# A decoder layer with top-k self attention: exact search in a loop, verdict on GpSimd worked out from the sums, two steps of TensorE reordered

### What does this kernel compute?

```
x: 4 x 512 x 256, ctx: 4 x 512 x 192; 16 heads of 64
dots = (q @ k.T) * 256**-0.5                  # self attention
thresh = top_k(dots, 51)[-1]                  # per row of 512
dots = where(dots >= thresh, dots, -max)
x = layernorm(x + softmax(dots) @ relu(v) @ W_out + b_out)
x = layernorm(x + cross_attention(x, ctx))    # plain softmax
x = layernorm(x + moe(x))                     # 8 experts, the best 2 of each token
```

### Which lines change?

The exact search works in a hardware loop on a copy of the tile, and `check` runs it for all four tiles of a group when one row of the group is not sound; only the smallest of the four sums is written and read. GpSimd takes over the first two steps of `pick` (the place, and the comparison with the 16 places) and finds from the place itself whether it lies within the 16, so `judge` starts from the sums of the below step and not from `found`. TensorE sums the flags after the first half of the self scores, and the transposing of x1 with its wait stands after `turn_self(p, 1)` and the projections of that turn; ScalarE's copies of it move along.

```diff
-                found = ss("found", [P, RING, 2, GT])
+                found = ss("found", [P, RING, GT])
...
-                best = ss("best", [P, ROUNDS, 8])
+                best = ss("best", [P, 8])
...
@@ -472,16 +473,25 @@
             def judge(g):
 
                 j = g % RING
-                alone(pool, found_ready, g + 1)
+                pool.wait_ge(below_step, 4 * GT * g + 10)
+                TS(place[:], cut_sum[:, j, :], 1.0 / CUT, float(K_TOP - 1), ALU.mult, ALU.add).then_inc(ok_step, 1)
                 TS(p_tmp[:, 4, :], cut_sum[:, j, :], 2.0 / CUT, float(T), ALU.mult, ALU.add).then_inc(ok_step, 1)
-                pool.wait_ge(ok_step, 3 * g + 1)
+                pool.wait_ge(ok_step, 5 * g + 1)
+                TT(picked[:, 0], places[:], place[:].rearrange("p (n o) -> p n o", o=1).to_broadcast([P, GT, WINDOW]),
+                   ALU.subtract).then_inc(apart_ready, 1)
+                pool.wait_ge(apart_ready, g + 1)
+                TS(picked[:, 0], picked[:, 0], 0.0, None, ALU.is_equal).then_inc(pick_ready, 1)
+                TS(p_tmp[:, 6, :], place[:], 0.0, WINDOW - 1.0, ALU.max, ALU.min).then_inc(ok_step, 1)
+                pool.wait_ge(ok_step, 5 * g + 3)
                 TT(p_tmp[:, 5, :], p_tmp[:, 4, :], sides[:, j, 2, :], ALU.add).then_inc(ok_step, 1)
-                alone(pool, ok_step, 3 * g + 2)
-                TS(p_tmp[:, 4, :], p_tmp[:, 5, :], 0.0, None, ALU.is_equal).then_inc(ok_step, 1)
-                pool.wait_ge(ok_step, 3 * g + 3)
+                TT(p_tmp[:, 7, :], p_tmp[:, 6, :], place[:], ALU.subtract).then_inc(ok_step, 1)
+                pool.wait_ge(ok_step, 5 * g + 5)
+                TS(p_tmp[:, 6, :], p_tmp[:, 7, :], 0.0, None, ALU.is_equal).then_inc(judge_step, 1)
+                TS(p_tmp[:, 4, :], p_tmp[:, 5, :], 0.0, None, ALU.is_equal).then_inc(judge_step, 1)
+                pool.wait_ge(judge_step, 2 * g + 2)
                 if g:
                     pool.wait_ge(ok_summed, g)
-                TT(row_ok[:], p_tmp[:, 4, :], found[:, j, 0, :], ALU.mult).then_inc(ok_ready, 1)
+                TT(row_ok[:], p_tmp[:, 4, :], p_tmp[:, 6, :], ALU.mult).then_inc(ok_ready, 1)
 
             def biased(res, bias, source):
 
@@ -691,12 +701,12 @@
             for p in range(-1, LAST + GROUPS):
                 c = p - SHIFT
                 old, weigh = self_group(p, 3), self_group(p, 4)
+                self_scores(p, 0)
                 if old is not None:
 
                     pe.wait_ge(ok_ready, old + 1)
                     after(pe, os_ready, (old - 1) // 2)
                     nc.tensor.matmul(ok_ps, ones_col[:], row_ok[:], start=True, stop=True).then_inc(ok_summed, 1)
-                self_scores(p, 0)
                 turn_cross(p, 2 * c - 1)
                 if p == SORT + 4:
                     count_places(0, 0, EARLY)
@@ -704,7 +714,7 @@
                     for h in range(2):
                         pe.wait_ge(turned_s[h], 2 * (weigh + 1))
                     pe.wait_ge(vs_copied, weigh // 2 + 1)
-                    after(pe, ok_read, 2 * upto(p - 2, NG))
+                    after(pe, ok_read, upto(p - 2, NG))
                     if weigh % 2 == 0:
                         after(pe, os_ready, weigh // 2)
                     weigh_values(os_ps, vs_sb[:, weigh // 2 % 3], ps_T, weigh % 2).then_inc(pvs_done, 1)
@@ -772,18 +782,6 @@
                         pe.wait_ge(turned_s[h], 2 * NG)
                         after(pe, turned_x[h], upto(2 * c + 1, 2 * NG))
                     turn_rows(b, pt)
-                b = turning(p)
-                if b is not None:
-
-                    pe.wait_ge(x1_ready, NT * (b + 1))
-                    for h in range(2):
-                        after(pe, turned_s[h], upto(2 * (p - 3) + 1, 2 * NG))
-                        after(pe, turned_x[h], upto(2 * c + 1, 2 * NG))
-                    for q in range(DC):
-                        for i in range(NT):
-                            last = nc.tensor.transpose(pt[q][:, i * P:(i + 1) * P], x1[:, i, q * P:(q + 1) * P], ident[:])
-                    last.then_inc(nt_ready, 1)
-                    pe.wait_ge(nt_copied, DC * (b + 1))
                 if m is not None:
 
                     after(pe, added, outs_before(p + 1))
@@ -805,6 +803,18 @@
                     pe.wait_ge(qks_ready, 2 * m + 1)
                     pe.wait_ge(ws_loaded[2], 16 * (m + 1))
                     project_v(ws_pair, x_T[:, 0], x_T[:, 1], P).then_inc(vs_proj, 1)
+                b = turning(p)
+                if b is not None:
+
+                    pe.wait_ge(x1_ready, NT * (b + 1))
+                    for h in range(2):
+                        after(pe, turned_s[h], upto(2 * (p - 3) + 2, 2 * NG))
+                        after(pe, turned_x[h], upto(2 * c + 1, 2 * NG))
+                    for q in range(DC):
+                        for i in range(NT):
+                            last = nc.tensor.transpose(pt[q][:, i * P:(i + 1) * P], x1[:, i, q * P:(q + 1) * P], ident[:])
+                    last.then_inc(nt_ready, 1)
+                    pe.wait_ge(nt_copied, DC * (b + 1))
                 if k is not None:
 
                     pe.wait_ge(vx_copied, k + 1)
@@ -984,13 +994,6 @@
                 b = p - SORT + 1
                 if 0 <= b < B - 1:
                     copy_x2(b, pt)
-                b = turning(p)
-                if b is not None:
-
-                    act.wait_ge(nt_ready, b + 1)
-                    after(act, qx_proj, PAIRS * b)
-                    for q in range(DC):
-                        nc.scalar.copy(x1_T[:, q, :], pt[q][:]).then_inc(nt_copied, 1)
                 if m is not None:
 
                     act.wait_ge(ks_proj, m + 1)
@@ -1009,6 +1012,13 @@
                 if old is not None:
                     copy_turned_self(old, 2)
                     copy_turned_self(old, 3)
+                b = turning(p)
+                if b is not None:
+
+                    act.wait_ge(nt_ready, b + 1)
+                    after(act, qx_proj, PAIRS * b)
+                    for q in range(DC):
+                        nc.scalar.copy(x1_T[:, q, :], pt[q][:]).then_inc(nt_copied, 1)
                 if k is not None:
 
                     act.wait_ge(qx_proj, k + 1)
@@ -1060,15 +1070,17 @@
             def exact_search(j, i):
 
 
-                scores = s_sb[:, j, i, :]
-                for q in range(ROUNDS):
+                dve.drain()
+                nc.vector.tensor_copy(exact[:], s_sb[:, j, i, :])
+                dve.drain()
+                with dve.Fori(0, ROUNDS - 1):
+                    nc.vector.max(best[:], exact[:])
                     dve.drain()
-                    nc.vector.max(best[:, q, :], scores)
+                    nc.vector.match_replace(exact[:], best[:], exact[:], TAKEN)
                     dve.drain()
-                    if q < ROUNDS - 1:
-                        nc.vector.match_replace(exact[:], best[:, q, :], scores, TAKEN)
-                        scores = exact[:]
-                nc.vector.tensor_copy(found[:, j, 1, i:i + 1], best[:, ROUNDS - 1, KTH:KTH + 1])
+                nc.vector.max(best[:], exact[:])
+                dve.drain()
+                nc.vector.tensor_copy(found[:, j, i:i + 1], best[:, KTH:KTH + 1])
                 dve.drain()
 
             def top(g, i):
@@ -1099,31 +1111,24 @@
 
                 j = g % RING
                 dve.wait_ge(below_step, 4 * GT * (g + 1))
-                nc.vector.tensor_scalar(place[:], cut_sum[:, j, :], 1.0 / CUT, float(K_TOP - 1), ALU.mult, ALU.add).then_inc(pick_step, 1)
-                dve.wait_ge(pick_step, 3 * g + 1)
-                nc.vector.tensor_tensor(picked[:, 0], places[:], place[:].rearrange("p (n o) -> p n o", o=1).to_broadcast([P, GT, WINDOW]),
-                                        ALU.is_equal).then_inc(pick_step, 1)
-                dve.wait_ge(pick_step, 3 * g + 2)
+                dve.wait_ge(pick_ready, g + 1)
                 nc.vector.tensor_tensor(picked[:, 1], picked[:, 0], next16[:], ALU.mult).then_inc(pick_step, 1)
-                dve.wait_ge(pick_step, 3 * g + 3)
-                nc.vector.tensor_reduce(found[:, j], picked[:], AX.X, ALU.add).then_inc(found_ready, 1)
+                dve.wait_ge(pick_step, g + 1)
+                nc.vector.tensor_reduce(found[:, j, :], picked[:, 1], AX.X, ALU.add).then_inc(found_ready, 1)
 
             def read_ok(g):
 
                 dve.wait_ge(ok_summed, g + 1)
-                nc.vector.tensor_copy(rows_ok[0:1, 0:GT], ok_ps).then_inc(ok_read, 1)
-                nc.vector.tensor_reduce(rows_ok[0:1, GT:GT + 1], ok_ps, AX.X, ALU.min).then_inc(ok_read, 1)
+                nc.vector.tensor_reduce(rows_ok[0:1, 0:1], ok_ps, AX.X, ALU.min).then_inc(ok_read, 1)
 
             def check(g):
 
                 dve.wait_ge(found_ready, g + 1)
-                alone(dve, ok_read, 2 * g + 2)
-                least = dve.value_load(rows_ok[0:1, GT:GT + 1], min_val=0, max_val=P)
```

(11 more changed lines are left out.)

### What does the profiler show before the change?

One profiled execution on the slowest core, in us unless ns is written; L12 is line 12 of the kernel. 1 busy time (PEld: TensorE's weight loads), 2 busy tenths in 40 slices (PEclk: granted clock), 3 DMA queues, 4 the chain that ended last, 5 costly groups with the idle time before them and its releaser, 6 DMA issues.

```text
span 2022.5 us, 36161 instructions
## 1 busy us (share of the span) xinstructions
PE 1558.4 (77%) x9826; PEld 1057.7 (52%) x9826; DVE 1472.2 (73%) x3704; ACT 1508.3 (75%) x3759; POOL 309.0 (15%) x1060
## 2 busy tenths in 40 slices
PE   4556565666888888878888888798768888888991
PEld 2334343444555555645555555465445656656891
DVE  3888988888898888869889988788875323453525
ACT  5787888787899988879889988888865343554671
POOL 0111111111111111111111111111110000031106
PEclk8677777787899989979989999899878988999996
DMA  3000000000000000000010000000000015211334
GB/s 107 10 14 12 10 20 15 12 9 22 22 18 28 20 17 17 25 25 17 18 38 20 20 17 25 25 18 15 20 9 12 22 38 202 89 52 46 102 100 128
DMA packets 58276, 72.44 MB, mean 36 GB/s; under 512 B 6288, under 2 KB 51088, under 8 KB 57744
## 3 DMA queue, kind: packets, MB, share of 16 engines
q1 hardware_dynamic: 54928, 61.11, 9.6%
q0 software_dynamic: 3072, 8.39, 1.3%
HBM read 50.47 MB, written 19.01 MB: 34 GB/s over the span
## 4 chain that ended last, share of the span: by engine, by line
PE 33%; issue 28%; DVE 22%; ACT 11%; POOL 3%; DVEq 2%; DMA 1%; SPq 0%; POOLq 0%; ACTq 0%
PE sc L585 5%; PE bank_a L576 5%; PE bank_b L763 5%; PE pt L591 4%; DVE next L1096 3%; DVE ps_sb L1134 3%; PE ox_ps L599 3%; DVE below L1085 3%; DVE neg_max L1143 3%; PE os_ps L599 3%; ACT side_unused L872 2%; PE sc L840 2%; ACT s_sb L864 2%; ACT side L876 2%; POOL y_pick L548 2%
## 5 line engine op out<-in xcount | busy, mean ns | idle before, releaser
L872 ACT ACTIVATE side_unused<-s_sb,neg_cut 128x512 bf16<-128x512 f32 x512 | 366.0, 736 | 0.0
L1134 DVE SCALAR_TENSOR_TENSOR ps_sb<-s_sb,found,ps_sb 128x512 f32<-128x512 f32 x256 | 181.5, 745 | 117.5 <-issue 91.4
L1143 DVE TENSOR_REDUCE neg_max<-sc 128x1 f32<-128x512 f32 x256 | 163.9, 682 | 138.2 <-PE sc L585 137.9
L895 ACT ACTIVATE px_sb<-sc,neg_max 128x512 f32<-128x512 f32 x256 | 174.5, 692 | 103.4 <-DVE neg_max L1143 102.8
L591 PE MATMUL pt<-ident,ps_sb 128*128 128x128 f32 x1024 | 156.7, 298 | 120.8 <-DVE ps_sb L1134 64.6
L864 ACT ACTIVATE s_sb<-sc 128x512 f32<-128x512 f32 x256 | 151.6, 605 | 120.7 <-PE sc L585 120.3
L591 PEld LDWEIGHTS pt<-ident,ps_sb 128*128 128x128 f32 x1024 | 120.3, 150 | 174.6 <-issue 91.2
L876 ACT ACTIVATE side<-s_sb,neg_cut 128x512 bf16<-128x512 f32 x256 | 184.6, 734 | 18.6 <-POOL neg_cut L454 18.5
L907 ACT COPY px_T<-pt 128x512 f32<-128x512 f32 x256 | 140.4, 604 | 62.6 <-PE pt L591 60.4
L591 PE MATMUL pt<-ident,px_sb 128*128 128x128 f32 x1024 | 153.8, 294 | 28.5 <-ACT px_sb L895 23.1
L885 ACT ACTIVATE ps_sb<-s_sb,neg_top 128x512 f32<-128x512 f32 x256 | 172.8, 736 | 0.0
(11 more groups left out here) (224 smaller groups left out, 3239.3 us busy)
## 6 DMA issues: line engine op xcount, KB each, us to landing
ws_pair<-w_self SPq DMA_DIRECT2D x96, 128.0 KB, 2.0
wx_pair<-w_cross SPq DMA_DIRECT2D x96, 128.0 KB, 2.0
x_pages<-blank SPq DMA_DIRECT2D x3, 1664.0 KB, 14.3
x_page<-x_pages SPq DMA_DIRECT2D x39, 128.0 KB, 2.1
y_rows<-y_page SPq DMA_DIRECT2D x39, 128.0 KB, 1.7
w_gu<-w_gate_up SPq DMA_DIRECT2D x8, 512.0 KB, 5.0
x_T<-xT SPq DMA_DIRECT2D x4, 512.0 KB, 3.9
x_res<-x SPq DMA_DIRECT2D x4, 512.0 KB, 4.0
```

The costliest lines, as they stand in the source:

```text
L872: ins = nc.scalar.activation(side_unused[:, i, :], s_sb[:, j, i, :], ACT.Sign, bias=neg_cut[:, j, c, i:i + 1], scale=1.0, accum_out=sides[ ...
L895: nc.scalar.activation(px_sb[:, k, :], sc[h][:], ACT.Exp, bias=neg_max[:, k:k + 1], scale=1.0, accum_out=sumx[:, pair % 2, at:at + 1]).the ...
L1134: nc.vector.scalar_tensor_tensor(out=ps_sb[:, i, :], in0=s_sb[:, g % RING, i, :], scalar=found[:, g % RING, 1, i:i + 1], in1=ps_sb[:, i, : ...
L1143: nc.vector.tensor_reduce(neg_max[:, k:k + 1], sc[h][:], AX.X, ALU.max, negate=True).then_inc(max_ready, 1)
```

### What were the times without the change?

| | |
|---|---|
| median of three | 2024.08 us |
| profiled execution | 2024.24 us, span 2022.5 us |
| TensorE busy | 1558.4 us (77%) |
| VectorE busy | 1472.2 us (73%) |
| ScalarE busy | 1508.3 us (75%) |
| GpSimd busy | 309.0 us (15%) |
| chain that ended last | PE 33%, issue 28%, DVE 22%, ACT 11%, POOL 3% |

### What was predicted before the run?

No engine alone was taken to set the time mid-run; TensorE, VectorE and ScalarE hand work to one another. From 2024 us, 51 us less and 30 us more gave 2003 us, between 1965 and 2042 us.

### Faster or slower?

Change in run time: +0.87%.

The changed kernel takes 2039.87 us (2039.27 to 2040.67, four runs) against 2022.88 us: a ratio of 1.0087, 95% interval 1.0068 to 1.0105, so 17 us slower. The profiled execution has a span of 2037.6 us, 15.1 us over the 2022.5 us of before.

The account below looks back on a forecast made before the run.

Parts of the forecast that it names:

- The search of four tiles: Near 1500 us, all four tiles of the group are searched, each after a copy, instead of one: 30 us more.
- The jump over the search: Idle time ahead of the mask, 67.1 us in 33 times; the looped search shortens the jump: 10 us less.
- TensorE freed of its wait for the verdict: Between 300 and 1550 us TensorE waits 53.9 us for GpSimd's verdict; with scores going first, 20 us less.
- The two small operations taken from VectorE: In 64 groups VectorE loses two small operations and the counts' copy: 32 us busy, worth 16 us less.
- The transposing of x1: Transposing x1 later takes TensorE off a wait of 6.6 us: 5 us less.
- The engines "about nine tenths busy": Mid-run, TensorE, VectorE and ScalarE are each nine tenths busy, none limiting alone; a saved VectorE microsecond is worth perhaps half.
- The other side: Fourfold search costs 34 us plus 15 for loop turns, some 15 gained: about 2058 us; slower by over 0.5%: 0.18.

### Why was the prediction wrong?

The prediction was 2003 us with faster as the likeliest side; the kernel took 2039.87 us, 0.87% slower than 2022.88 us. That lies inside the stated range of 1965 to 2042 us, but on the other side of before. The main cause, by runs: three parts of the change that were counted at 41 us less (TensorE's new order with the verdict from the sums, GpSimd's part of the pick, the later transposing) together cost about 21 us, and the search of four tiles in place of one costs 30 us, as forecast (2009.49 us with the unsound tile alone, 2039.87 us with four). The shorter code of the looped search gives back 33 us, where 10 had been counted. The 21 us are from two kernels that both have the loop for the unsound tile alone: without the rest of the change 0.9836 of the time before, with it 0.9938. In their traces the second is 19.3 us behind the first when it reaches the searched group.

- **The search of four tiles, counted at 30 us more.** Right in size. From the flag to the mask the searched group took 53.2 us, and 15.1 us before: 38 us more, not the 31 that were worked out, as a turn of the loop takes 1.86 us (2.1 in the fourth tile) in place of 1.60. Against the same kernel with the loop for the unsound tile alone (17.1 us in that group) it is 36 us more in the group and 30.4 us in the time. Of the difference, 2.7 us is a lead that the changed kernel already had before that group.
- **The jump over the search, counted at 10 us less.** The right direction, mis-sized by a factor of three. Only the total of the idle time was read, and not its two kinds. In the kernel before most jumps leave 1.3 to 1.6 us between flag and mask, but 12 leave 3.5 us or more; with the loop none is over 1.4 us but that of the last group (1.8). The loop alone made the kernel before 33 us faster. Dead code in the jumped block, with nothing else changed, made a kernel 79 us slower (2009.49 to 2088.04 us) with 51 jumps of 3 us or more where there had been none. In each of the 83 jumps of 3 us or more in the traces an instruction packet lands 1.3 to 1.6 us before the mask; of the 418 short ones none has a packet that starts later than 0.9 us after the flag and lands before the mask. The Trainium skill, "Runtime: NRT & Kernel Launch", section "Instruction fetch mechanics", states that a taken branch whose target is outside the window already fetched forces a DMA fetch before execution goes on. The traces agree with it: the long jumps are those with a fetch inside, and are 2.2 us longer than the others.
- **TensorE freed of its wait for the verdict, counted at 20 us less.** This step failed. The wait did fall, from 103.0 to 43.9 us over the whole span, but it was not what limited the turn. With the sum behind the scores VectorE got the flags later (its wait for the sum 30.7 us, 15.0 with the old order), and TensorE waited 20.5 us (3.1 with the old order) for VectorE's reading of them ahead of the next product in the same bank. With only the sum put back ahead of the scores the wait for the verdict was 92.2 us again and the kernel 5.2 us faster (2034.72 us). The verdict from the sums was not early either: in a turn compared with before it came 2.94 us after the same operation of VectorE, and 2.98 us before the change.
- **The two small operations taken from VectorE, counted at 16 us less.** This step failed. VectorE saved about 0.5 us per group and then waited 49.0 us in all, 1.04 us in the one group compared in detail, for GpSimd to deliver the comparison, which stood in GpSimd's own order behind a move of the cut that waits for ScalarE. From group 33 to group 62 the changed kernel lost 10.3 us against before; with the pick back on VectorE it lost nothing there. Because GpSimd's part had gained some 7 us in the earlier groups, the whole is 4.4 us (2035.48 us against 2039.87).
- **The transposing of x1, counted at 5 us less.** It was not tried alone. TensorE's own waits around it stay about the same: 9.2 + 1.6 us ahead of it and 7.7 us behind it before, 14.3 us ahead and 5.7 us behind after. But VectorE's wait for ScalarE's copy of the cross attention projection that follows grew in those four turns from 9.1 to 26.3 us in all, and it stayed in each kernel that kept the later transposing. How much of these 17 us reached the time is not shown.
- **The engines "about nine tenths busy".** From 300 to 1550 us the trace of before has TensorE at 80%, VectorE at 84% and ScalarE at 85%. The forecast that a microsecond saved on VectorE is worth half of one rested on this picture, and no run tests it.
- **The other side**, 2058 us with the waits merely passed on and a dear loop, was the right side with a part of the right reasons. The waits were passed on, though mainly to the reading of the flags and to GpSimd: TensorE's wait for the keys' low halves grew by 13 us (29.0 to 42.1). The loop had its price, but its 24 turns cost about 8 us and not 15. It lacked the gain of the shorter code.

What stays open: undoing the order gives 5.2 us and undoing GpSimd's part 4.4 us, one at a time. The remaining 11 or so of the 21 us are their combination or belong to the later transposing; no run had both undone beside the other, and none the transposing. Nor is it shown why the shorter code gives 33 us when 12 jumps of 2.2 us make 26; the granted clock was higher in that kernel too, 0.896 against 0.884.

A reading that fell on the way: that the early lead of the changed kernel, 19.7 us by group 22, came from the order or from GpSimd. With the written-out search back and all the rest of the change in place the lead was 1.0 us, and with the loop alone on the old kernel it was 18.2 us.

### What carries over to other kernels?

In these kernels a branch that is nearly always taken over a block was paid in the length of the block: keep rare code short, with a loop, and count how many of its skips are of the dear kind, since their sum hides two levels. To tell the kinds apart, look for an instruction packet inside the skip. The rare path's own cost comes after that, but widening it from one tile to four still cost 30 us in the single group that used it; the best kernel measured here (1985.64 us) has the loop and the narrow test, and nothing else of the change. Before a step is moved to an idle engine, look at what that engine has ahead of it in its own order at that time: its low busy share (15% here) says nothing about when it is free. And before a long wait is removed, ask who gets its result later for it: here a wait of 103.0 us was more than halved, and with that step undone the kernel was 5.2 us faster.

### What did the runs show that was not expected?

- The skip of a block costs 0.9 to 1.7 us or about 3.6 us, with only a few between. Counted by the searches' maxima, replacements and copies in the program, the long kind came in none of the groups with 20 in the block, in 12 and 20 groups with 56, and in 51 with 76.
- Where the long skips fall depends on the code around them: the same written-out block had 12 of them in the kernel before and 20 in the changed kernel with that block put back, twelve in a row. Against before, that kernel lost 14.0 us between groups 47 and 62; the same kernel with the loop for the single tile lost 4.6 us there.
- A turn of the instruction loop on VectorE took 1.86 us in the first three tiles (1502.21 - 1500.34 in the second one is 1.87), against 1.60 us when written out, and 2.1 us in the fourth tile. What made the fourth slower was not tried.
